# A mixture-of-experts phase in 21 blocks of 128 rows instead of 14 of 256, with rows stationary and weights moving

**Trace summary.** The page is one execution under the profiler, slowest core; times in us unless marked ns, Lnnn a source line. Parts: engine busy times, 40 slices in busy tenths (PEclk is TensorE's granted clock), DMA queues, the critical chain, the costliest instruction groups (busy, mean ns, idle before and its releaser), DMA issues. The chain is left out here.

```text
span 1406.7 us, 25495 instructions
## 1 busy us (share of the span) xinstructions
PE 1215.6 (86%) x9571; PEld 961.8 (68%) x9571; DVE 863.8 (61%) x1975; ACT 673.3 (48%) x1519; POOL 534.8 (38%) x540
## 2 busy tenths in 40 slices
PE   2999999999996967679999658898888849999876
PEld 2677777777774445556777558898888837777544
DVE  6665565555543246667777556666676376777676
ACT  3355444454542321246676325544554136666565
POOL 3355554555554000167887631001100431171132
PEclk9999999999998988789999669999999978999987
DMA  6000000000001052111010336465653270000000
GB/s 179 8 5 12 12 1 12 12 1 2 1 1 23 0 152 69 50 40 43 25 41 11 124 121 211 164 203 180 202 173 106 64 193 19 17 13 2 2 7 20
DMA packets 59929, 88.63 MB, mean 63 GB/s; under 512 B 8640, under 2 KB 49808, under 8 KB 59808
## 3 DMA queue, kind: packets, MB, share of 16 engines
q1 hardware_dynamic: 57696, 81.49, 18.6%
q0 software_dynamic: 2112, 5.51, 1.4%
HBM read 81.48 MB, written 5.51 MB: 62 GB/s over the span
## 5 line engine op out<-in xcount | busy, mean ns | idle before, releaser
L906 POOL TENSOR_SCALAR a_arena<-a_arena 112x487 f32<-112x487 f32 x128 | 192.7, 1516 | 175.3 <-DVE a_arena L1117 175.3
L1198 ACT ACTIVATE a_arena<-banks,a_arena 112x487 f32<-112x487 f32 x128 | 84.2, 663 | 192.1 <-DVE a_arena L1111 192.1
L1111 DVE TENSOR_REDUCE a_arena<-banks 112x2 f32<-112x974 f32 x64 | 75.0, 1173 | 101.0 <-PE banks L997 101.0
L93 PE MATMUL banks<-f_x_high,f_up_high 128*128 128x256 f32 x448 | 128.6, 287 | 3.6 <-DVE f_up_low L1995 2.2
L94 PE MATMUL banks<-f_x_low,f_up_high 128*128 128x256 f32 x448 | 128.1, 286 | 0.0
L95 PE MATMUL banks<-f_x_high,f_up_low 128*128 128x256 f32 x448 | 128.1, 286 | 0.0
L397 POOL TENSOR_TENSOR a_arena<-a_arena 112x375 f32<-112x375 f32 x128 | 114.7, 921 | 24.2 <-ACT a_arena L704 24.0
L513 PE MATMUL banks<-ident,a_arena 112*126 112x112 f32 x768 | 105.7, 275 | 12.0 <-POOL a_arena L397 9.6
L513 PEld LDWEIGHTS banks<-ident,a_arena 112*126 112x126 f32 x768 | 77.4, 143 | 46.0 <-issue 27.4
L2037 POOL DMA_INDIRECT f_arena<-f_rows,f_arena x28 | 32.7, 1166 | 190.8 <-PE banks L2075 172.7
L2201 DVE TENSOR_TENSOR f_arena<-banks,f_arena 128x512 f32<-128x512 f32 x56 | 38.6, 689 | 107.3 <-ACT f_arena L2177 107.3
(11 more groups left out here) (341 smaller groups left out, 3345.0 us busy)
## 6 DMA issues: line engine op xcount, KB each, us to landing
f_arena<-in_L_ffn_w1T SPq DMA_DIRECT2D x14, 1024.0 KB, 5.7
f_arena<-in_L_ffn_w3T SPq DMA_DIRECT2D x14, 1024.0 KB, 4.8
f_arena<-in_L_ffn_w2T SPq DMA_DIRECT2D x14, 1024.0 KB, 5.9
a_arena<-in_ctxT SPq DMA_DIRECT2D x24, 375.0 KB, 4.8
a_arena<-in_ctx SPq DMA_DIRECT2D x16, 375.0 KB
f_y<-f_arena SPq DMA_DIRECT2D x14, 256.0 KB, 5.3
a_arena<-in_L_xattn_Wkv SPq DMA_DIRECT2D x2, 1024.0 KB, 9.8
a_arena<-in_fside_BxSxS SPq DMA_DIRECT2D x8, 164.1 KB, 2.4
```

Of the source, the lines that this page charges most:

```text
L93: pe.matmul(out, sh, mh, start=start, stop=False)
L906: pool.tensor_scalar(z, z, inv[:, n % 4, s:s + 1], None, ALU.mult).then_inc(p_ready, 1)
L1111: dve.tensor_reduce(negmax[:, n % 4, :], banks[0:T, 0:2, 0:KEYS], AX, ALU.max, negate=True).then_inc(max_ready, 1)
L1198: act.activation(prob[n % PR][s][:, 0:KEYS], banks[0:T, s, 0:KEYS], ACT.Exp, bias=negmax[:, n % 4, s:s + 1], accum_out=total[:, n % 4, s:s ...
```

**Timings so far.**

| quantity | value |
|---|---|
| time, median of 3 runs | 1405.8 us (1404.17 to 1408.46) |
| profiled execution: its own time, its span | 1408.43 us, 1406.7 us |
| TensorE matmul busy | 1215.6 us, 86% of the span |
| VectorE busy | 863.8 us, 61% |
| ScalarE busy | 673.3 us, 48% |
| GpSimd busy | 534.8 us, 38% |
| DMA bytes | 88.63 MB |
| first row transpose of the expert blocks | starts at 826.7 us |
| last row transpose of the expert blocks | 1069.7 us |
| last addition into x of the phase | starts at 1130.21 us |

**Reference program.**

```python
x = x + jnp.tanh(g_ffn[2]) * _L2_ffn_ref(_layernorm(x, axis=-1), L2_ffn_wg, L2_ffn_w1, L2_ffn_w3, L2_ffn_w2)
...
        logits = x @ wg.T
        logits = SOFTCAP * jnp.tanh(logits / SOFTCAP)
        probs = jax.nn.softmax(logits, axis=-1)
        topk_vals, topk_ids = jax.lax.top_k(probs, TOP_K)
        topk_w = topk_vals / jnp.sum(topk_vals, axis=-1, keepdims=True)
        route = jnp.zeros((T, NUM_EXPERTS), dtype=x.dtype)
        route = route.at[jnp.arange(T)[:, None], topk_ids].set(topk_w)
        h1 = jnp.einsum('th,eih->tei', x, w1)
        h3 = jnp.einsum('th,eih->tei', x, w3)
        act = jax.nn.gelu(h1, approximate=False) * h3
        expert_out = jnp.einsum('tei,ehi->teh', act, w2)
        out = jnp.einsum('teh,te->th', expert_out, route)
```

**Patch.** A block has 128 places, so 21 blocks hold any routing. In the inner layer the transposed rows (128x128) are stationary and the weights move, 512 columns at a time, so the result has rows on partitions; after gelu and gate, TensorE transposes it in eight 128x128 tiles, and the high and low parts are made from there. Raw weight slabs go round a ring of five buffers instead of three. The low part of the third slab is made by GpSimd, in four pieces. The last two blocks come back by one-hot matmul, and the routing weight now sits in the one-hot matrix: it is brought into slot order by 16 more small matmuls on a three-way bf16 split of the weights. Long runs of removed lines are cut; they stand in the listing above.

```diff
+    def tensor_weights(self, pe):
+        pe.wait_ge(self.s_parts_made, 3)
+        for n in range(2 * B):
+            mm = pe.matmul(self.psW, self.hot[:, n, 0:P], self.weights[:, n].rearrange("t j h -> t (j h)"),
+                           start=(n == 0), stop=(n == 2 * B - 1))
+        mm.then_inc(self.s_weights_listed, 1)
...
+        whole = self.best.rearrange("t k b -> t (k b)")
+        dve.wait_ge(self.s_weighted, 1)
+        for j in range(3):
+            stepped(dve.tensor_copy(self.part[j], whole))
+            settle()
+            if j < 2:
+                stepped(dve.tensor_tensor(self.remain[j], whole, self.part[j], ALU.subtract))
+                whole = self.remain[j]
+                settle()
+            dve.tensor_tensor(self.weights[:, :, j, :], self.inside[:, :, K - self.late:K],
+                              self.part[j].unsqueeze(2).to_broadcast([T, 2 * B, self.late]), ALU.mult
+                              ).then_inc(self.s_parts_made, 1)
+        dve.wait_ge(self.s_weights_listed, 1)
+        dve.tensor_reduce(self.slot_weight, self.psW.rearrange("p (j h) -> p h j", j=3), AX, ALU.add
+                          ).then_inc(self.s_slot_weighted, 1)
...
-    SIZE = 256
-    HALVES = SIZE // P
+    SIZE = P
     BLOCKS = (2 * R + E * SIZE - 1) // SIZE
-    GROUPS = IC // 2
+    LATE = 2
+    HI = I // 2
+    QC = HI // P
     SLAB = DC * I
+    RING = 5
     rows_dram = nc.dram_tensor("f2_rows", (R, D), F32).ap()
     y_dram = nc.dram_tensor("f2_y", (BLOCKS * SIZE, D), F32).ap()
...
+        raw_place = m.sb("raw", [P, RING * SLAB])
+        raw = [raw_place[:, j * SLAB:(j + 1) * SLAB] for j in range(RING)]
+        gel_place = m.sb("gel", [P, 4 * HI])
...
-        ps1, ps3 = ([m.ps(f"{n}_{j}") for j in range(3)] for n in ("ps1", "ps3"))
+        ps1, ps3, psH = ([m.ps(f"{n}_{j}") for j in range(2)] for n in ("ps1", "ps3", "psH"))
...
         def low_weights(eng, k, s, parts=1):
             high, rest = slab_parts(k, s)
+            whole = raw[(3 * k + s) % RING]
             eng.wait_ge(w_high[s], k + 1)
+            if k == 1:
+                eng.wait_ge(w_low[s], 1)
             for j in range(parts):
                 part = slice(j * SLAB // parts, (j + 1) * SLAB // parts)
-                op = eng.tensor_tensor(rest[:, part], raw[s][:, part], high[:, part].bitcast(F32), ALU.subtract)
+                op = eng.tensor_tensor(rest[:, part], whole[:, part], high[:, part].bitcast(F32), ALU.subtract)
             op.then_inc(w_low[s], 1)
...
             def load(k, e):
                 for s, z in enumerate(("L2_ffn_w1T", "L2_ffn_w3T", "L2_ffn_w2T")):
...
+                    n = 3 * k + s
+                    if n >= RING:
+                        sp.wait_ge(w_low[(n - RING) % 3], (n - RING) // 3 + 1)
+                    sp.dma_start(raw[n % RING].rearrange("p (c i) -> p c i", c=DC if s < 2 else IC),
                                  io[z][bass.ds(e, 1)].rearrange("e (c p) i -> p (e c) i", p=P)
-                                 ).then_inc(raw_loaded[s], 16)
+                                 ).then_inc(raw_loaded[n % RING], 16)
...
+            sp.wait_ge(rows_loaded[0], 16)
+            for k in range(1, BLOCKS):
+                load(k, sp.value_load(routing.expert[0:1, k:k + 1], min_val=0, max_val=E - 1))
+                if k > 2 and k - 3 < BLOCKS - LATE:
                     store(k - 3)
+            store(BLOCKS - LATE - 1)
...
+                pool.indirect_dma_start(rows[k % 2], None, rows_dram,
+                                        bass.IndirectOffsetOnAxis(routing.token[:, 0, k:k + 1], 0)
+                                        ).then_inc(rows_loaded[k % 2], 16)
...
-            for k in range(2, BLOCKS):
-                gather(k)
+            for k in range(1, BLOCKS):
+                if k + 1 < BLOCKS:
+                    gather(k + 1)
+                low_weights(pool, k, 2, 4)
             pool.wait_ge(zeros_stored, 16)
             for j in range(2):
                 pool.wait_ge(w_low[j], BLOCKS)
-                pool.wait_ge(y_stored[j], 16 * ((BLOCKS - j) // 2))
+                pool.wait_ge(y_stored[j], 16 * ((BLOCKS - LATE + 1 - j) // 2))
             for b in range(B):
...
+            def up(k, j):
+                n = 2 * k + j
+                if j == 0:
                     pe.wait_ge(x_low, k + 1)
...
+                if n > 1:
+                    pe.wait_ge(gated_done, n - 1)
                 for s, ps in enumerate((ps1, ps3)):
...
+                    if j == 0:
+                        pe.wait_ge(w_low[s], k + 1)
+                    for c in range(DC):
+                        mm = split_product(pe, ps[n % 2], [z[:, c, :] for z in xs[k % 2]],
+                                           [w[:, s, c, j * HI:(j + 1) * HI] for w in up_w[k % 2]],
+                                           start=(c == 0), stop=(c == DC - 1))
                 mm.then_inc(up_ready, 1)
-            def down(k, h):
-                pe.wait_ge(h_low, GROUPS * (k + 1))
+            def turn_hidden(n):
+                pe.wait_ge(gated_done, n + 1)
+                if n > 1:
+                    pe.wait_ge(h_low, n - 1)
+                for c in range(QC):
+                    mm = pe.transpose(psH[n % 2][:, c * P:(c + 1) * P], gated[n % 2][:, c * P:(c + 1) * P], ident[:])
+                mm.then_inc(h_turned, 1)
+            def down(k):
+                pe.wait_ge(h_low, 2 * k + 2)
                 pe.wait_ge(w_low[2], k + 1)
-                if h == 0 and k:
+                if k > BLOCKS - LATE:
+                    pe.wait_ge(late_moved, k - (BLOCKS - LATE))
+                elif k:
                     pe.wait_ge(y_moved, k)
-                if h == 0 and not k:
-                    pe.wait_ge(routing.s_token_made, 1)
+                else:
+                    pe.wait_ge(routing.s_slot_weighted, 1)
                 for c in range(IC):
-                    mm = split_product(pe, psY[:, D * h:D * h + D], [z[:, c, P * h:P * h + P] for z in hs[k % 2]],
+                    mm = split_product(pe, psY[:, 0:D], [z[:, c, :] for z in hs[k % 2]],
                                        [w[:, c, :] for w in down_w[k % 2]], start=(c == 0), stop=(c == IC - 1))
-                if h:
-                    mm.then_inc(y_ready, 1)
+                mm.then_inc(y_ready, 1)
             norm.tensor(pe)
             norm.wait(pe)
             routing.tensor_logits(pe)
             routing.tensor_count(pe)
             routing.tensor_lists(pe)
+            routing.tensor_weights(pe)
             turn(0)
             for k in range(BLOCKS):
...
+                up(k, 0)
+                if k:
+                    turn_hidden(2 * k - 1)
+                if k + 1 < BLOCKS:
+                    turn(k + 1)
+                up(k, 1)
+                turn_hidden(2 * k)
+                if k:
+                    down(k - 1)
+            turn_hidden(2 * BLOCKS - 1)
+            down(BLOCKS - 1)
+            pe.wait_ge(spread_made, LATE)
+            pe.wait_ge(gated_done, 2 * BLOCKS)
             for b in range(B):
-                for h in range(HALVES):
+                for h in range(LATE):
+                    if b == 0:
+                        pe.wait_ge(late_moved, h + 1)
                     mm = pe.matmul(back[b // 2][0:T, D * (b % 2):D * (b % 2) + D], spread[:, h, b * T:(b + 1) * T],
-                                   ys[(BLOCKS - 1) % 2][:, h, :], start=(h == 0), stop=(h == HALVES - 1))
+                                   ys[(BLOCKS - LATE + h) % 2], start=(h == 0), stop=(h == LATE - 1))
                 if b % 2:
                     mm.then_inc(back_ready, 1)
         @block.scalar
         def _(act):
             def split(k, s):
-                act.wait_ge(raw_loaded[s], 16 * (k + 1))
+                n = 3 * k + s
+                act.wait_ge(raw_loaded[n % RING], 16 * (n // RING + 1))
                 if k > 1:
                     if s < 2:
-                        act.wait_ge(up_ready, GROUPS * (k - 1))
+                        act.wait_ge(up_ready, 2 * (k - 1))
                     else:
                         act.wait_ge(y_ready, k - 1)
-                act.copy(slab_parts(k, s)[0], raw[s]).then_inc(w_high[s], 1)
+                act.copy(slab_parts(k, s)[0], raw[n % RING]).then_inc(w_high[s], 1)
...
+            def gelu(n):
+                act.wait_ge(up_ready, n + 1)
+                if n > 1:
+                    act.wait_ge(gated_done, n - 1)
+                act.activation(gel[n % 2], ps1[n % 2], ACT.Gelu).then_inc(gel_done, 1)
+            def high_hidden(n):
+                k, j = n // 2, n % 2
+                act.wait_ge(h_turned, n + 1)
+                if k > 1 and j == 0:
+                    act.wait_ge(y_ready, k - 1)
+                act.copy(hs[k % 2][0][:, QC * j:QC * (j + 1), :].rearrange("p c s -> p (c s)"), psH[n % 2]
+                         ).then_inc(h_high, 1)
+            def move_late(h):
+                k = BLOCKS - LATE + h
```

(125 more changed lines are left out.)

114 lines of the change are left out of this document (14 added, 100 removed).

**Effect.** Faster: a run takes 0.95% less time than it did.

The changed kernel takes 1395.6 us (median of 14 runs) where the kernel before takes 1408.3 us (14 runs, timed beside it). The ratio is 0.9905, with a 95% interval of 0.9885 to 0.9926, so the change gives about 13 us. The forecast was 28.

What follows compares the result with a forecast made beforehand. A loop outside TensorE's own work was to set the pace at 12.0 us per block: 20 blocks 240, filling 5, last block 31, so 276 us against 304 from the first transpose, 28 less: 1378 us, range 1360 to 1400.

Steps and rivals of the forecast that it cites:

- TensorE is no longer the limit: Expert blocks: TensorE, busy 28.24 of 30 us before, would need 10.8 us per new block and no longer set the pace.
- fall of padding: Expert blocks: padding was said to fall from 3584 to 2688 places.
- DMA needs 9.5 us per block at full share: Expert blocks: DMA must bring 3.1 MB per block for three slabs, about 9.5 us at full share.
- The loop from second product over ScalarE's two copies, VectorE's subtraction, gate and transposes back to the second product: Expert blocks: this chain sets the pace, 10.6 us, some 11.2 with handovers, 12.0 per block with 0.8 added.
- GpSimd's subtraction disturbs VectorE: Expert blocks: GpSimd's subtraction, about 4.9 us per slab, slows VectorE operations of two SBUF inputs; 0.8 us added per block.
- The ends, 5 us for filling and 31 for the last block: Expert phase: first block's extra filling takes 5 us, the last block with its less hidden gathers 31.

**Why the prediction was partly right and what failed.**

Main cause of the measured outcome: in the expert phase TensorE got less work but no longer sets the pace. Its own work per block of 128 is 9.45 us (a block of a later variant in which it waits for nothing), or 198 us for 21 blocks. A block nevertheless takes 12.67 us, because three weight slabs per block must pass DMA, ScalarE, VectorE and GpSimd in a fixed order, and TensorE waits for the outcome. 21 x 12.67 = 266 us is no less than the 14 x 18.7 = 262 us of before. What remains as gain in the profiled phase, 11 us from first row transpose to last addition, is at the ends. When only the order of these handovers was loosened (two ScalarE copies swapped, stores and gathers moved by one block) with all work kept, a block took 11.35 us, the kernel 1373.1 us, and the ratio to the kernel before went from 0.9905 (0.9885 to 0.9926) to 0.9743 (0.9688 to 0.9798).

- *Faster, within the range.* The forecast was 1378 us with 1360 to 1400; measured 1395.6. Direction right; the gain is 13 us where 28 was forecast.
- *TensorE is no longer the limit.* Right: its busy share between 900 and 1050 us fell from 92% to 83%. Its own work was put at 10.8 us per block and is 9.45, mainly because ten transposes were put at 0.22 us each and four of them take 0.60 together; the error does no harm, since it is off the limit. (The forecast's fall of padding "from 3584 to 2688" is that of all places; padding falls from 1792 to 896.)
- *DMA needs 9.5 us per block at full share.* Near: a share of 0.75 in 12.67 us is 9.5 us (from the forecast's own 3.1 MB at 186 / 0.55 GB/s it would be 9.2). As a mean it is no limit, but single slabs came late.
- *The loop from second product over ScalarE's two copies, VectorE's subtraction, gate and transposes back to the second product sets the pace, 11.2 us plus 0.8 for contention, so 12.0 in each of 20 blocks.* The failed step. The chain is real, and a block in which it alone counts takes 11.52 to 11.56 us. But of 18 blocks only 5 were such. In 7, slabs came 1.0 to 2.4 us late for ScalarE and rows 1.8 to 3.4 us late for TensorE (12.7 to 15.0 us); in 3 the second product took 4.3 us instead of 2.8 at a lower clock (13.05 us); 3 had late slabs and a slow second product (14.0 to 15.0 us). The average over the phase was 12.67. The error of 0.67 us times 20 blocks is 13 us, and the ends took 3 us more than forecast; 5 us gained outside the phase, which no step had forecast, hide part of it. The forecast had summed one chain and given the arrival of slabs and rows, and the clock, nothing in that sum.
- *GpSimd's subtraction disturbs VectorE.* Right, and mis-sized: a slab on VectorE went from 2.285 to 2.84 us, 0.55 on the chain where 0.8 was set, and GpSimd's four pieces, put at 4.9 us, took about 7. The Trainium skill, "SBUF — State Buffer", section "SBUF: two separate sides", says that when VectorE works on two SBUF inputs and GpSimd reads SBUF too, whichever starts first has a shared pair of ports for its whole instruction and the other waits; by that, the trace agrees: both subtractions stretched. But GpSimd's subtraction did more than stretch one operation: it also put off the gather behind it. With three quarters of it left out a block took 11.82 us and the whole kernel 1372.9 us. The price of those three quarters is thus 0.85 us per block, 17 us in 20.
- *The ends, 5 us for filling and 31 for the last block, 36 together.* Measured 292.5 - 253.4 = 39 us; near.
- *The lower clock was not in the forecast.* TensorE had run at 1.00 between 900 and 1050 us and runs at 0.93. It does lie on the chain: blocks that differ in it alone took 13.05 and 11.54 us. It isn't the main cause: with the gathers a block earlier and eight more products in one wait for the gate of each block, 5 of 18 second products were slow instead of 11 and the clock was 0.97 instead of 0.92, yet the period was 12.70 us beside 12.66 without the extra products, for ScalarE then waited longer for slabs.

The waits stand in for one another. Removing late rows alone changed nothing (1392.1 us, 12.66 us per block). Swapping two ScalarE copies alone gave 12.43 us and 1385.0 us; with stores later as well, 12.00 and 1373.4; with rows earlier on top, 11.35 and 1373.1. The last step shows in the profiled execution only, not in the times.

Three things stay open. Of the 16 us between the two profiled executions 5 lie outside the phase, and runs of one kernel spread over 13 us. How much of the period is due to late slabs and how much to the clock was not separated, as each changes when the other does. And it was not tried whether the third slab's low part does better back on VectorE with all work kept.

**What to carry to other kernels.**

When a block gets shorter, list every chain of handovers that must turn once per block, with the DMA queue's order and the gathers among them, and take the longest in each block, not the one with the best story; here the chain that was summed gave 11.5 us, and its neighbours made 12.67 of it. Removing a single wait can move it elsewhere (here from late rows to the gate, and from the gate to slabs and rows), so loosen neighbouring ones together before judging. And a queue's order is a dependency: loads stood behind a store that waited for VectorE, and moving that store took a block from 12.43 to 12.00 us and the kernel from 1385.0 to 1373.4 us.

**What the runs showed of the hardware.**

TensorE's clock fell after short waits. In the changed kernel, after a wait of 1.26 us for the gate, 24 products of 256 columns ran at a clock of 0.61; one block later, after a wait of 0.17 us, at full clock (windows of the two second products):

```profile
965.30:969.70 4.40, 4.40 (x24) 4.40 (x25) 4.34 (x4) 0.23 (x1) 3.50 (x2) 0.61 0.58 188
978.30:981.40 3.10, 3.10 (x24) 2.89 (x24) 3.10 (x3) 0.25 (x1) 2.96 (x2) 1.00 0.41 90
```

The same 24 products took 4.4 instead of 3.1 us: in the slow case the first 18 started about 0.21 us apart and the last six 0.12, the distance of the fast case throughout, so the clock of 0.61 is a mean over its two levels of 1.2 and 2.4 GHz. A wait of the same length was not followed by a slow product in every block: after 1.29 us of waiting, the second product that began at 1004.74 us ran at full clock. That the waits matter at all is shown by the extra products in them, which raised the clock of 900 to 1050 us from 0.92 to 0.97. The Trainium skill, "TensorE: Matmul & The Clock Gate", section "HAM oscillation — how this bites in real kernels", describes such a fall of the clock when TensorE waits for data between groups of products; the trace agrees in kind, with 0.93 on average over 900 to 1050 us against 1.00 before.

Two subtractions that each read two SBUF tensors, on VectorE and GpSimd at once, both stretched: 2.285 to 2.84 us for 128x2048 on VectorE, and for 128x512 on GpSimd 1.28 us (with three quarters of its pieces left out) to 1.73.

A gather issued by GpSimd while VectorE was inside such a subtraction waited for its end. In the changed kernel 9 of the 16 gathers between 860 and 1060 us started inside one; they took 2.83 to 2.85 us and ended 0.83 or 0.84 us after it. The other 7 started about 0.15 us before one and took 0.96 us, as all did with three quarters of GpSimd's subtraction left out, when none started inside one. One of each kind, GpSimd's gather and VectorE's subtraction:

```profile
979.14 2.84 POOL L2066 DMA_INDIRECT f_arena<-f_rows,f_arena  x1
978.07 3.08 DVE L2025 TENSOR_TENSOR f_up_low<-f_arena,f_up_high 128x2048 fp32r<-128x2048 f32 x1
...
990.66 0.96 POOL L2066 DMA_INDIRECT f_arena<-f_rows,f_arena  x1 [0.15 <-issue]
990.81 2.28 DVE L2025 TENSOR_TENSOR f_up_low<-f_arena,f_up_high 128x2048 fp32r<-128x2048 f32 x1
```
